# A graph layer with slice attention: edge sums kept in an on-chip ring, one-hot matrices built in batches, slices stored turned

## The edit

In the main pass a chunk now belongs to a node tile: 17 chunks to each of 98 tiles, 1666 in all. The accumulator is a ring of seven tiles of 128 nodes with 16 spare columns and a 17th plane of one row that holds degrees. The type products of a tile run two periods behind its chunks and are read by VectorE straight from PSUM; the group results, their addition in memory, the reading back and the buffer of zeros are gone. ScalarE clears a tile's place in the ring. The spot matrices are built by four VectorE instructions for 17 chunks, and hits by one, 16 columns wide; TensorE has a third, small product per chunk for the degrees, and the add is 272 wide instead of 256. The list's offsets are loaded one at a time, not fifteen together. The gathered rows have one buffer of 17 chunks instead of two of 15. The slice weights are turned in the main pass and stored turned together with x. The output pass starts its loads of 42 tiles in the token stage. In the preparation a partition holds seven whole rows of 1 KB that follow one another in memory, the sums are not zeroed, the accumulator is cleared on chip, and the folding of the weights happens beside the last turns.

```diff
+CPT = -(-E // N)
+LOC = 16
+CHUNKS = TILES * CPT
+EP = CHUNKS * P
+assert EP >= E
+TPT = 7
+TURNS = TILES // TPT
+MC = TPT * CPT
+RING = TPT * P
+PLANES = DH * R
+AW = (PLANES + 1) * LOC
+assert TURNS * TPT == TILES and MC <= P and R * LOC == P
 PAD_TYPE = 64
-WORK_GROUPS = -(-E // GROUP)
-MG_LAST = WORK_GROUPS - (PREPS - 1) * MG
-assert 1 < MG_LAST <= MG
-TAIL = [(PREPS - 1, place) for place in range(MG_LAST, MG)] + [(PREPS, place) for place in range(LAG + 1)]
+BATCH = ((0, 5), (5, 9), (9, 13), (13, 17))
+NB = len(BATCH)
+BANKS = 3
+BACK = 2
+TAIL = 4
...
+    def nodes(a, i):
+        return a[i * RING:(i + 1) * RING, :].rearrange("(p k) d -> p k d", k=TPT)
...
+            for i in range(TURNS):
+                if i + XR < TURNS:
+                    load_x(i + XR)
+                if i + 1 < EDGE_TURNS:
+                    load_edges(2 * i + 2)
+                    load_edges(2 * i + 3)
+                store_table(i)
+                if i:
+                    store_base(i - 1)
...
-                sp.dma_start(flat[:, bass.ds(i * ZERO, ZERO)], zero[:, :]).then_inc(zero_out, 16)
...
+                if i == 0:
+                    nc.gpsimd.memset(acc[:, :, :], 0.0).then_inc(acc_ok, 1)
...
+                if FOLD_AT <= i <= FOLD_AT + 2 * DH:
+                    fold(i - FOLD_AT)
...
+        sp.dma_start(mid[bass.ds(t * P, P), :], sx[:, k, :]).then_inc(sx_out[k], 16)
...
+            nc.vector.scalar_tensor_tensor(out=sx[:, k, HG:ROW], in0=m[:, 0:D] if general else p_acc[:, 0:D], scalar=deg[:, 1:2],
+                                           in1=bs[:, k, :], op0=ALU.mult, op1=ALU.add).then_inc(xs_ok, 1)
...
+        nc.scalar.activation(sx[:, k, 0:HG], p_lg[:, :], ACT.Copy).then_inc(swT_ok, 1)
...
+                e = nc.tensor.transpose(p_lg[:, j * P:(j + 1) * P], sw[:, j * P:(j + 1) * P], ident[:, :])
...
-                def accumulate(g, b):
-                    start = pool.value_load(start_row[0:1, 1, bass.ds(g * CH, 1)], min_val=0, max_val=NP)
-                    pool.wait_ge(res_ok, g + 1)
-                    pool.sem_inc(passed, 1)
-                    pool.dma_start(sums[bass.ds(start, WIN), 0:MW], res[:, b, :], accum_op=ALU.add).then_inc(accumulated, 16)
...
-                                if c == 5:
-                                    if first and place == 2:
-                                        pool.wait_ge(zero_out, 16 * LATE_PARTS)
-                                        pool.sem_inc(passed, 1)
-                                    accumulate(g - 2, b)
-                                if c == CH - 1:
-                                    pool.wait_ge(accumulated, (g - 1) * 16)
-                                    pool.sem_inc(passed, 1)
                             pool.indirect_dma_start(
-                                out=rows[:, b, c, :], out_offset=None, in_=table,
-                                in_offset=bass.IndirectOffsetOnAxis(ap=idx[:, b, c:c + 1], axis=0),
-                            ).then_inc(gathered[b][c], 16)
-                several(pool, PREPS, turn)
-                for g in (WORK_GROUPS - 2, WORK_GROUPS - 1):
-                    accumulate(g, g % 2)
-                    pool.wait_ge(accumulated, 16 * (g + 1))
...
+                                out=rows[:, c, :], out_offset=None, in_=table,
+                                in_offset=bass.IndirectOffsetOnAxis(ap=idx[:, k, c:c + 1], axis=0),
+                            ).then_inc(gathered[c], 16)
...
+                def clear(i, k):
+                    t = i * TPT + k
+                    act.wait_ge(msg_ok, t + 1)
+                    act.wait_ge(deg_ok, t * 2 + 1)
+                    nc.scalar.activation(acc[:, :, slot(k)], acc[:, :, slot(k)], ACT.Copy, scale=0.0).then_inc(cleared, 1)
...
-                def build(g, b, c, fresh, new):
-                    q = g * CH + c
-                    if c == 0:
-                        dve.wait_ge(kd_ok, g + 1)
-                    if not fresh:
-                        dve.wait_ge(summed, q - SR + 1)
-                    nc.vector.tensor_scalar(spot[:, c % SR, :], count[:, :], kd[:, b, 0, c:c + 1], None, ALU.is_equal).then_inc(built, 1)
-                    if c == 0:
-                        if not new:
-                            dve.wait_ge(deg_ps, g - 1)
-                        nc.vector.tensor_scalar(hits[:, b, :], count[:, :], kd[:, b, 1, 0:1], None, ALU.is_equal).then_inc(counted, 1)
-                    else:
-                        dve.wait_ge(counted, q)
-                        nc.vector.scalar_tensor_tensor(out=hits[:, b, :], in0=count[:, :], scalar=kd[:, b, 1, c:c + 1], in1=hits[:, b, :],
-                                                       op0=ALU.is_equal, op1=ALU.add).then_inc(counted, 1)
-                def add(g, b, c, slot, at, early):
-                    q = g * CH + c
-                    if c == 0:
-                        dve.wait_ge(acc_zero, g + 1)
-                    if not (early and c == 0):
+                def build(i, k, n):
+                    c0, c1 = BATCH[n]
+                    p = i * TPT + k
+                    nc.vector.tensor_tensor(
+                        spot[:, c0:c1, :],
+                        count[:, :].rearrange("p (a n) -> p a n", a=1).to_broadcast((P, c1 - c0, P)),
+                        kl[:, 0, bass.ds(p * CPT + c0, c1 - c0)].rearrange("p (c a) -> p c a", a=1).to_broadcast((P, c1 - c0, P)),
+                        ALU.is_equal).then_inc(built, 1)
+                def tally(i, k):
+                    p = i * TPT + k
+                    nc.vector.tensor_tensor(
+                        hits[:, k, :, :],
+                        count[:, 0:LOC].rearrange("p (a n) -> p a n", a=1).to_broadcast((P, CPT, LOC)),
+                        kl[:, 1, bass.ds(p * CPT, CPT)].rearrange("p (c a) -> p c a", a=1).to_broadcast((P, CPT, LOC)),
+                        ALU.is_equal).then_inc(counted, 1)
+                def wrap(lap):
+                    a, spare = acc[:, :, 0:LOC], acc[:, :, RING:RING + LOC]
+                    nc.vector.tensor_tensor(a, a, spare, ALU.add).then_inc(folded, 1)
+                    dve.wait_ge(folded, lap * 2 - 1)
+                    nc.vector.memset(spare, 0.0).then_inc(folded, 1)
+                def add(q, c, at, first):
+                    if not first:
                         dve.wait_ge(added, q)
                     dve.wait_ge(summed, q + 1)
-                    a = acc[:, b, :, bass.ds(at, LOC)]
-                    nc.vector.tensor_tensor(a, a, p_chunk[:, slot, 0:D].rearrange("p (a l) -> p a l", l=LOC), ALU.add).then_inc(added, 1)
...
+                                start_row[0:1, bass.ds(q, 1)], engines=(ENG.DVE,), min_val=0, max_val=RING - 1,
+                                skip_runtime_bounds_check_because="the offsets lie inside the ring when the flag is clear")
...
+                            add(q, c, at[0], first and k == 0 and c == 0)
+                            if ahead and c == 6:
+                                tally(i + (k + 1) // TPT, (k + 1) % TPT)
+                            for n, (c0, c1) in enumerate(BATCH):
+                                if ahead and c == c1 - 1:
+                                    build(i + (k + 1) // TPT, (k + 1) % TPT, n)
...
+                    back = BANKS if c >= BANKS else min(b for b in range(1, CPT) if (c - b) % CPT % BANKS == c % BANKS)
+                    if not (first and k == 0 and c < BANKS):
+                        pe.wait_ge(added, q - back + 1)
+                    for h in range(DH):
+                        nc.tensor.matmul(p_chunk[:, c % BANKS, h * P:(h + 1) * P], rows[:, c, h * P:(h + 1) * P],
+                                         spot[:, c, :], start=True, stop=True)
+                    nc.tensor.matmul(p_chunk[0:1, c % BANKS, D:AW], ones_bf[:, :], hits[:, k, c, :],
+                                     start=True, stop=True).then_inc(summed, 1)
+                def messages(i, k, n):
+                    t = i * TPT + k
+                    if n == 0:
+                        done = CPT * (t + BACK) - 3
+                        pe.wait_ge(added, min(done, CHUNKS) if isinstance(done, int) else done)
+                        if k == 0:
+                            behind(pe, folded, i * 2)
+                        behind(pe, xs_ok, t)
+                        nc.tensor.matmul(p_acc[:, D:MW], acc[0:1, PLANES, slot(k)], ones[0:1, 0:1], start=True, stop=True)
+                    for a in range(n * PLANES // MSG, (n + 1) * PLANES // MSG):
+                        e = nc.tensor.matmul(p_acc[:, 0:D], acc[:, a, slot(k)], w_sb[:, a // R, a % R, :],
+                                             start=(a == 0), stop=(a == PLANES - 1))
+                    if n == MSG - 1:
                         e.then_inc(msg_ok, 1)
...
+            for k in range(KEPT):
+                sp.dma_start(sl[:, k, :], mid[k * P:(k + 1) * P, :]).then_inc(sl_in[k], 16)
...
+            for t in range(KEPT, TILES):
```

(152 more changed lines are left out.)

1104 lines of the change are left out of this document (451 added, 653 removed).

## The computation

```python
h = layernorm(x)
msg = einsum('nd,rde->rne', h, weight)[edge_type, src]
m = segment_sum(msg, dst); deg = maximum(segment_sum(ones, dst), 1)
x = x + h @ sl_w.T + sl_b + m / deg
y = layernorm(x)
sw = softmax(((y @ W_x + b_x) @ W_slice + b_slice) / clip(temperature, 0.1, 5), axis=-1)   # 8 heads, 64 slices
token = einsum('hnc,hng->hgc', y @ W_fx + b_fx, sw) / (sw.sum(n) + 1e-5)
out_slice = attention(token @ W_q, token @ W_k, token @ W_v)
out = x + einsum('hgc,hng->nhc', out_slice, sw) @ W_out + b_out
```

## Where the time went without the edit

| | us |
|---|---|
| time, median of 3 | 2870.13 (2868.89 to 2870.54) |
| span of the profiled execution | 2859.9 |
| preparation, to | 285 |
| main pass, to | 2575 |
| token stage, to | 2612 |
| output pass, to | 2859.9 |

### Its profile

The page is one execution under the profiler, slowest core; times in us unless marked ns, Lnnn a source line. Parts: engine busy times, 40 slices in busy tenths (PEclk is TensorE's granted clock), DMA queues, the critical chain, the costliest instruction groups (busy, mean ns, idle before and its releaser), DMA issues. The chain is left out here.

```text
span 2859.9 us, 59857 instructions
## 1 busy us (share of the span) xinstructions
PE 2465.4 (86%) x13777; PEld 2066.9 (72%) x13777; DVE 1996.9 (70%) x7088; ACT 1003.8 (35%) x2850; POOL 1968.2 (69%) x2094
## 2 busy tenths in 40 slices
PE   5767888888898989898888888888898898876999
PEld 4556777777786777777777777777777777743888
DVE  5874678777787877777777777777777787753111
ACT  2331134343343433343443434343343434341222
POOL 5664777777777777777777777777777777720333
PEclk9886999999999999999999999999999999995999
DMA  7994545454544455454545445454445444431776
GB/s 204 229 213 158 153 130 135 130 137 126 134 134 132 132 136 137 129 137 132 132 131 134 132 130 139 127 140 130 136 128 137 134 130 132 133 81 58 241 242 204
DMA packets 239278, 412.27 MB, mean 144 GB/s; under 512 B 45424, under 2 KB 157232, under 8 KB 237905
## 3 DMA queue, kind: packets, MB, share of 16 engines
q0 software_dynamic: 95904, 232.95, 32.0%
q1 hardware_dynamic: 143026, 175.34, 20.3%
HBM read 303.08 MB, written 105.05 MB: 143 GB/s over the span
## 5 line engine op out<-in xcount | busy, mean ns | idle before, releaser
L1118 POOL DMA_INDIRECT a_rows<-table,a_idx x1665 | 1634.5, 982 | 508.1 <-issue 446.8
L1321 PEld LDWEIGHTS ap_chunk<-a_spot,a_rows 128*128 128x128 f32 x6660 | 1001.2, 198 | 526.6 <-DVE a_spot L1221 242.1
L1321 PE MATMUL ap_chunk<-a_spot,a_rows 128*128 128x128 f32 x6660 | 1071.2, 286 | 272.0 <-DVE a_acc L1242 210.9
L1302 PE MATMUL ap_acc<-w_sb,a_acc 128*128 128x256 f32 x3552 | 995.6, 394 | 0.0
L1242 DVE TENSOR_TENSOR a_acc<-a_acc,ap_chunk 128x256 f32 x1665 | 686.4, 412 | 179.4 <-PE ap_chunk L1321 170.2
L1221 DVE TENSOR_SCALAR a_spot<-a_count,a_kd 128x128 f32<-128x128 f32 x1665 | 505.5, 304 | 349.5 <-issue 287.1
L1302 PEld LDWEIGHTS ap_acc<-w_sb,a_acc 128*128 128x128 f32 x3552 | 613.7, 198 | 40.6 <-issue 0.7
L1229 DVE SCALAR_TENSOR_TENSOR a_hits<-a_count,a_kd,a_hits 128x128 bf16<-128x128 f32 x1554 | 535.2, 344 | 0.0
L830 ACT ACTIVATE s_ex<-s_lg,s_least 128x64 f32<-128x64 f32 x784 | 261.3, 334 | 440.8 <-DVE s_least L792 440.6
L1150 ACT ACTIVATE a_res<-ap_acc 128x256 f32<-128x256 f32 x111 | 42.8, 386 | 633.2 <-PE ap_acc L1302 633.2
L1523 POOL TENSOR_TENSOR o_xb<-o_sl,o_bo 128x256 f32<-128x256 f32 x98 | 71.2, 727 | 239.7 <-PE op_T L1536 125.9
(11 more groups left out here) (152 smaller groups left out, 1847.4 us busy)
## 6 DMA issues: line engine op xcount, KB each, us to landing
o_sl<-mid SPq DMA_DIRECT2D x98, 384.0 KB, 3.3
a_rows<-table,a_idx POOLq DMA_INDIRECT x1665, 2.8
mid<-s_sw SPq DMA_DIRECT2D x98, 256.0 KB
sums<-a_res POOLq DMA_DIRECT2D x111, 128.5 KB
s_m<-sums SPq DMA_DIRECT2D x98, 128.5 KB
s_bs<-base SPq DMA_DIRECT2D x98, 128.0 KB
mid<-s_xs SPq DMA_DIRECT2D x98, 128.0 KB
out<-o_ot SPq DMA_DIRECT2D x98, 128.0 KB, 2.1
```

The costliest lines, as they stand in the source:

```text
L1118: pool.indirect_dma_start(out=rows[:, b, c, :], out_offset=None, in_=table, in_offset=bass.IndirectOffsetOnAxis(ap=idx[:, b, c:c + 1], axi ...
L1302: e = nc.tensor.matmul(p_acc[:, b, 0:D], acc[:, b, n, :], w_sb[:, n // R, n % R, :], start=(n == 0), stop=(n == DH * R - 1))
L1321: m = nc.tensor.matmul(p_chunk[:, (place * CH + c) % CR, h * P:(h + 1) * P], rows[:, b, c, h * P:(h + 1) * P], spot[:, c % SR, :], start=T ...
```

## Measured

Change in run time: +1.3%.

The changed kernel took 2905.37 us (median of 4, 2889.87 to 2909.01); the kernel before, timed beside it, 2869.51 us. The ratio is 1.0127, with a 95% interval of 1.0099 to 1.0154: slower by 1.3%, small but clear of the noise. The profiled execution's span is 2905.6 us.

A forecast was written before the change was run, and what follows sets the result against it. GpSimd was taken to bound the main pass, TensorE the output pass. From 2870 us, 100 (main pass), 60 (preparation) and 60 (output pass) were taken off to give 2650 us, range 2560 to 2760.

The forecast's parts named there:

- GpSimd bounds the main pass: Main pass: without its additions GpSimd takes 1.251 us a chunk, at best 176 us less; 1.29 taken, 110 us saved.
- The 10 us for a longer drain: End of the main pass: a longer drain takes about 10 us off the 110 us saved there.
- TensorE gets the turning and a small product per chunk: Main pass: these added works about cancel against fewer type products, 98 x 16 instead of 111 x 16.
- Preparation 60 us less: Preparation: with less zeroing and longer rows, 285 us fall to about 225, bound by TensorE and GpSimd.
- Output pass 60 us less: Output pass, bound by TensorE: the turning (59.7 us) leaves and loads start earlier, 60 us saved.
- The way to a slower kernel that was named: Main pass: VectorE's offset loads and large builds make a chunk 1.5 us, 238 us more, about 2880; slower: 0.06.
- forecast 100: Main pass with its drain: 110 us saved at 1.29 us a chunk, less about 10 for the drain.

## Looking back

### Why the prediction was wrong

Forecast were 2650 us, with 93% for faster. Measured were 2905 us, slower by 1.3%.

**The main cause.** The new degree product, whose stationary operand is one column wide and which runs once per chunk of 128 edges, cost TensorE 0.3 us each time, where the forecast left it next to nothing. Without it the kernel took 2656 us, and with its stationary operand widened to 128 columns, everything else and the computation unchanged, 2667 us, 7.2% faster than the kernel before (ratio 0.9283). In the stretch from 1000 to 2000 us the chunk took 1.460 us with it as written, and TensorE was 98% busy; without it the chunk took 1.289 us. The product stands between products with 128-column stationary operands. A chunk's products and one type product (a slice of the accumulator by the weights of a type), which take 0.88 us by their starts in the kernel before, took 1.17 us with the narrow product between them, 0.99 with the wide one. A second narrow product right behind the first added only 0.023 to 0.029 us a chunk to the time. So 0.11 of the 0.29 us is what such a product costs at any width, and the rest is the change of shape, paid on the way in and on the way out, about 0.1 us each. The rows show with it that the weight load on either side starts with its own product and not ahead of it; a product 128 columns wide and one row deep, once per tile, shows the same step (0.53 instead of 0.43 us for the product behind it). The Trainium skill's page "TensorEngine Tiling (Array Packing)", section "Key Properties", says that changing the tiling mode drains TensorE. If the operand's shape sets the mode, the cost by that rule would fall at each change of shape, which the starts and the doubled product agree with; that the one-column operand runs in another tiling mode is not shown by any run here.

**"GpSimd bounds the main pass, at best at 1.251 us a chunk, once its additions to memory leave; I take 1.29."** The bound was right and hidden by the above; its size was misread. With the wide product the chunk took 1000/766 = 1.305 us, with none 1.289. The 1.251 counted 0.980 us of gather and 0.271 of GpSimd's own issue, and left out the 24 of 1000 us of gaps that the profile put down to TensorE and ScalarE. These were none longer than the 0.3 us of the others, and they stayed: with no degree product per chunk the gather is 0.983 and the gap 0.305 us, 1.289 in all. So the bound already stood at 0.980 + 0.304 = 1.284 us in the rows before, 1666 x 0.073 = 122 us less at best and not 176. That 1.29 was chosen for other reasons (TensorE near its limit, single offset loads) and met it is luck. In the kernel as changed TensorE's 1.434 us a chunk lie over that, and GpSimd waited 132 us of 1000 for it. The 10 us for a longer drain had the wrong sign: from the last chunk's product to the token stage it went from 68 to 51 us.

**"TensorE gets the turning and a small product per chunk, which about cancels against fewer type products."** This is the step that failed: the small product was given no price of its own. By the starts the 208 type products fewer (1776 to 1568, 0.43 us each) free about 90 us and the four turnings a tile (0.11 us each) take about 43, which are estimates from rows; what is left would pay for 0.03 us a chunk, and the product measured 0.29. The kernel before had the warning beside it: its own degree product was 128 columns wide, stood 0.02 us ahead of the next product and cost some 0.1 in all, and the diff put one of width 1 in its place and 15 times as often. The forecast did not ask what the new shape does to the instructions next to it, and it called TensorE near its limit: at 1.209 us busy a chunk against a bound of 1.29, 0.29 us more could not be absorbed. The turning was no surprise: with three of the four left out the time fell by 39 us.

**"Preparation 60 us less."** Too much: 26. It had leaned on the zeros and on short rows as the bound, and the 285 us it started from hold 21 us of the main pass, whose first product came at 263.8; the end forecast was 225, and it came at 237.7. The DMA share fell from 0.79 to 0.57, so the memory side was relieved, but GpSimd's adds (144 of its 162.8 us busy, 0.74 us each) and the steps between engines kept their pace, and clearing the accumulator put 13 us more on GpSimd. Which of them sets the end was not tried.

**"Output pass 60 us less."** 42 in that stage and 6 in the token stage, 48 in all. The turning left, TensorE then ran with 3.2 us of idle time, and its products alone are 171.7 of 175.8 us.

**The way to a slower kernel that was named** (VectorE held up by its single offset loads and large builds) is not the one that came. VectorE was idle 329.5 us of 1000 before its adds, 314.8 of them waiting for TensorE; the builds fell from 226 (spot) and 252 us (hits) of 1000 to 133 for both. The time named for it, 2880, was near the result by chance, and it is also a slip in the sum: 238 us were counted over the kernel before and added to the forecast of 2650; on the kernel before, with the other stages' 120 us off, they give 2870 + 238 - 120 = 2988.

The kernel with the wide product is the change with this one step taken out. By stages its span is 28.8 us shorter in the preparation (forecast 60), 119.8 in the main pass with its drain (forecast 100; about 102 in the chunks and 18 in the drain) and 47.4 in token stage and output pass together (forecast 60). That its 2667 us stand so near the 2650 rests in part on these errors, which go both ways.

### What to carry to other kernels

A small product on TensorE is not priced by its columns. Look at the shape of its stationary operand and at those of its neighbours: a one-column operand between 128-column ones cost 0.18 us more than the same product made 128 wide, on an engine that was near full. Keep the shape, or put the narrow products together (two in a row cost 38 to 49 us more in the whole kernel than one), and price a new instruction by the starts of the ones around it, not by its own length in a row. And when the bound is taken from one engine, add up the next engine's time per step before believing the gain: here TensorE stood at 1.21 us under GpSimd's 1.36. And a gap that the profile puts down to another engine, but that is no longer than the engine's own gaps, is part of its own step: here it stayed when the other engine was relieved.

### What the runs showed of the hardware

- A bf16 product with a one-column stationary operand and 16 moving columns between f32 products of 128-column operands: 0.54 us instead of 0.44 to its start behind a chunk, 0.09 to 0.10 to the next product, and 0.54 instead of 0.44 for the two records of the product behind it. Twice in a row: 0.03 us more.
- The same with 128 stationary columns: 0.44, 0.03 and 0.52 us. Some of its cost is still behind it (0.52 against 0.44 us).
- An f32 product with a stationary operand one row deep and 128 columns wide between full ones: 0.31 us from its start to the next product, and 0.53 instead of 0.43 for the product behind it.
- GpSimd's gathers of 128 rows followed one another at 0.983 us plus a gap of 0.305, with no wait for any engine longer than 0.3 us: 1.289 us a chunk.
- TensorE idle for 11% of a stretch was not spare: a product worth 0.11 us a chunk by its starts, put into the kernel before, made it 3.2% slower, and GpSimd's wait for the group's result rose from 2.9 to 53.6 us in 1000.
